# Expert layer: every expert on every token, against each expert on the tokens that were sorted to it in DRAM

## The diff under test

A new phase takes the place of the old one, in both calls. It works on two halves of 2048 tokens. For each half it normalises and routes the tokens, counts for each expert how many tokens chose it, and gives every (token, choice) pair a row in a DRAM buffer in which each expert's rows are contiguous and begin on a multiple of 512; 4096 pairs fill at most 15 tiles of 512 rows. GpSimd scatters the normalised rows there by indirect DMA (128 rows each), and SyncE reads the tiles back, with the weights and biases of the expert that owns each tile, whose number is read from SBUF at run time. TensorE transposes the rows to channels, runs the unit, transposes the output back, and SyncE stores it to a second buffer. GpSimd gathers each token's two output rows, VectorE weighs and adds them, and TensorE transposes the sum back to channels. The shared network runs on the eight chunks as before, four of them before the tiles and four behind them. The weights of each tile are loaded and split anew. The state-space layer ahead of the first call also writes zeros to the row buffers.

The core of the diff (the routing arithmetic, the normalisation and the removed phase are left out):

```diff
+HALF_TOK = TOK // 2
+TILES = 2 * HALF_TOK // CH + N_EXP - 1
+HALF_CH = NCH // 2
+GROUPS = HALF_TOK // P
+
+
+def moe_phase(nc, name, X, K, w, xs_dram, ys_dram):
...
+    RING = 4
+    RAWS = 3
+    ROWS = 6
+    OUTS = 3
+    NT2 = 2 * TILES
+    UNITS = NT2 + NCH
+    HEAD = HALF_CH
+    R = 15
...
+            def load_weights(n):
+                q = n + 1
+                after(sp, s["w_lo"], q - RAWS + 1)
+                e = expert_of(n)
+                sp.dma_start(raw[q % RAWS][:], w["moe_w"][bass.ds(e + 1, 1), :, :].rearrange("o p c -> (o p) c")).then_inc(raw_loaded[q % RAWS], 16)
+
+            def load_rows(n):
+                a, j = n // TILES, n % TILES
+                after(sp, s["tx_in"], n - ROWS + 1)
+                after(sp, s["y_kept"], n - ROWS + 1)
+                e = expert_of(n)
+                sp.dma_start(bt[n % ROWS][:], w["moe_bias_e"][bass.ds(e + 1, 1), :, :].rearrange("o p c -> (o p) c")).then_inc(rows_loaded[n % ROWS], 16)
+                if j == 0:
+                    sp.wait_ge(scattered[a], 2 * GROUPS * 16)
+                sp.dma_start(rows[n % ROWS][:], xs_dram[a][j * CH:(j + 1) * CH, :].rearrange("(u p) d -> p u d", p=P)).then_inc(rows_loaded[n % ROWS], 16)
+
+            def store(n):
+                a, j = n // TILES, n % TILES
+                sp.wait_ge(s["yt"], n + 1)
+                sp.dma_start(ys_dram[a][j * CH:(j + 1) * CH, :].rearrange("(u p) d -> p u d", p=P), yt[n % OUTS][:]).then_inc(stored[a][n % OUTS], 16)
...
+            for n in range(5):
+                load_weights(n)
+            for n in range(ROWS):
+                load_rows(n)
+            for n in range(NT2):
+                if n + 5 < NT2:
+                    load_weights(n + 5)
+                if n >= 1:
+                    store(n - 1)
+                if n + ROWS < NT2:
+                    load_rows(n + ROWS)
+            store(NT2 - 1)
...
+            def rows_to_channels(n):
+                pe.wait_ge(rows_loaded[n % ROWS], 32 * (n // ROWS + 1))
+                if n == 0:
+                    pe.wait_ge(s["route"], 2 * R)
+                after(pe, s["tx_hi"], n)
+                after(pe, s["tx_lo"], n)
+                for u in range(SUB):
+                    m = pe.transpose(bank_p[0][:, u * P:(u + 1) * P], rows[n % ROWS][:, u, :], K["ident"][:])
+                m.then_inc(s["tx_in"], 1)
...
+            def outputs_to_rows(n):
+                pe.wait_ge(s["y_kept"], n + 1)
+                after(pe, s["yt"], n)
+                if n == 0:
+                    pe.wait_ge(s["lg"], NCH)
+                after(pe, s["mixed_added"], len([c for c in range(NCH) if MIX_AT[c] < n + HEAD + 1]))
+                for u in range(SUB):
+                    m = pe.transpose(bank_p[1][:, u * P:(u + 1) * P], y[n % 2][:, u * P:(u + 1) * P], K["ident"][:])
+                m.then_inc(s["y_back"], 1)
...
+            up(0)
+            ranks(0)
+            for c in (4, 5):
+                to_tokens(c)
+            up(1)
+            down(0)
+            for c in (4, 5):
+                from_tokens(c)
+            up(2)
+            down(1)
+            for c in (6, 7):
+                logits(c - 2)
+                to_tokens(c)
+            up(3)
+            down(2)
+            for c in (6, 7):
+                from_tokens(c)
+            down(3)
+            for c in (6, 7):
+                logits(c)
+            ranks(1)
+            for n in range(2):
+                rows_to_channels(n)
+            up(HEAD)
+            for g in range(HEAD, UNITS):
+                n = tile_of(g)
+                if g + 1 < UNITS:
+                    up(g + 1)
+                if n + 2 < NT2:
+                    rows_to_channels(n + 2)
+                if 1 <= n <= NT2:
+                    outputs_to_rows(n - 1)
+                for c in range(NCH):
+                    if MIX_AT[c] == g:
+                        mixed_to_channels(c)
...
+            def split_high(n):
+                q = n + 1
+                to = Wsh if n < 0 else Wt[n % RING]
+                act.wait_ge(raw_loaded[q % RAWS], 16 * (q // RAWS + 1))
+                if n >= RING:
+                    act.wait_ge(s["down"], n - RING + HEAD + 1)
+                act.activation(to[:, 0, :], raw[q % RAWS][:], ACT.Copy).then_inc(s["w_hi"], 1)
...
+            for n in range(3):
+                split_high(n)
+            gate(1)
+            for n in range(2):
+                high(n)
+            gelus(HEAD)
+            for g in range(HEAD, UNITS):
+                n = tile_of(g)
+                if g + 1 < UNITS:
+                    gelus(g + 1)
+                if n + 2 < NT2:
+                    high(n + 2)
+                if n + 3 < NT2:
+                    split_high(n + 3)
+                if n < NT2:
+                    keep_y(n)
...
+            def split(n):
+                q = n + 1
+                to = Wsh if n < 0 else Wt[n % RING]
+                dve.wait_ge(s["w_hi"], q + 1)
+                dve.tensor_tensor(to[:, 1, :], raw[q % RAWS][:], to[:, 0, :].bitcast(F32), ALU.subtract).then_inc(s["w_lo"], 1)
...
+            def mix(c):
+                a, i = c // HALF_CH, c % HALF_CH
+                dve.wait_ge(gathered[c % 2], 2 * SUB * 16 * (c // 2 + 1))
+                dve.wait_ge(s["route"], (a + 1) * R)
+                after(dve, s["mixed_back"], c)
+                for u in range(SUB):
+                    m = dve.tensor_scalar(mixed[:, u, :], got[c % 2][:, u, 0, :], wt[a][:, 0, i * SUB + u:i * SUB + u + 1], None, ALU.mult)
+                m.then_inc(s["mixing"], 1)
+                dve.wait_ge(s["mixing"], 6 + c + 1)
+                for u in range(SUB):
+                    m = dve.scalar_tensor_tensor(mixed[:, u, :], got[c % 2][:, u, 1, :], wt[a][:, 1, i * SUB + u:i * SUB + u + 1], mixed[:, u, :], ALU.mult, ALU.add)
+                m.then_inc(s["mixed"], 1)
...
+            choose(1)
+            place(1)
+            for n in range(3):
+                split(n)
+            for n in range(2):
+                low_rows(n)
+            hidden_low(HEAD)
+            for g in range(HEAD, UNITS):
+                n = tile_of(g)
+                if g + 1 < UNITS:
+                    hidden_low(g + 1)
+                if n + 2 < NT2:
+                    low_rows(n + 2)
+                if 1 <= n <= NT2:
+                    keep_rows(n - 1)
+                if n + 3 < NT2:
+                    split(n + 3)
+                for c in range(NCH):
+                    if MIX_AT[c] == g:
+                        mix(c)
+                        add_mixed(c)
...
+            def scatter(a, u):
+                if u == 0:
+                    pool.wait_ge(s["slots"], a + 1)
+                if u % SUB == 0:
+                    pool.wait_ge(s["xt"], a * HALF_CH + u // SUB + 1)
+                for k in range(2):
+                    pool.indirect_dma_start(xs_dram[a], bass.IndirectOffsetOnAxis(slot_i[a][:, k, u:u + 1], 0), xt[a][:, u, :], None).then_inc(scattered[a], 16)
+
+            def gather(c):
+                a, i = c // HALF_CH, c % HALF_CH
+                if i == 0:
+                    for q in range(OUTS):
+                        pool.wait_ge(stored[a][q], 16 * stores_of(a, q))
+                after(pool, s["mixed"], c - 1)
+                for u in range(SUB):
+                    for k in range(2):
+                        at = slot_i[a][:, k, i * SUB + u:i * SUB + u + 1]
+                        pool.indirect_dma_start(got[c % 2][:, u, k, :], None, ys_dram[a], bass.IndirectOffsetOnAxis(at, 0)).then_inc(gathered[c % 2], 16)
+
+            for c in range(HALF_CH):
+                power(c)
+            for u in range(GROUPS):
+                scatter(0, u)
+                if u % SUB == SUB - 1:
+                    power(HALF_CH + u // SUB)
+            for u in range(GROUPS):
+                scatter(1, u)
+            for c in range(NCH):
+                gather(c)
...
+            for part in unused_rows:
+                blocks = part.rearrange("(q p i) d -> q p (i d)", q=TILES, p=P)
+                for q in range(TILES):
+                    sp.dma_start(blocks[q], X[:, TOK:TOK + CH]).then_inc(s["rows_cleared"], 16)
+            sp.wait_ge(s["rows_cleared"], 2 * TILES * 16)
```

More of the change, by code:

```diff
@@ L156, in ffn_phase @@
         rw = ph.sb("rw", [P, N_EXP])
         rb = ph.sb("rb", [P, N_EXP])
[L158 to L166, removed]
+        tri = ph.sb("tri", [P, P])
@@ new lines, in moe_phase @@
+        seg = ph.sb("seg", [P, N_EXP * GROUPS])
+        tab = ph.sb("tab", [P, N_EXP + 4 + TILES])
+        x_stat = ph.sb("x_stat", [P, SUB, 6])
+        x_mv = [ph.sb(f"x_mv{i}", [P, SUB, 2]) for i in range(2)]
+        x_var = [ph.sb(f"x_var{i}", [P, SUB]) for i in range(2)]
+        x_rsd = [ph.sb(f"x_rsd{i}", [P, SUB]) for i in range(2)]
+        x_off = [ph.sb(f"x_off{i}", [P, SUB]) for i in range(2)]
+        xt = [ph.sb(f"xt{a}", [P, GROUPS, D]) for a in range(2)]
```

(249 more changed lines are left out.)

428 lines of the change are left out of this document (173 added, 255 removed).

## What the kernel has to compute

```python
logits = xf @ router_w.T + router_b
routing = jax.nn.softmax(logits, axis=-1)
sel_w, sel_idx = jax.lax.top_k(routing, TOP_K)          # 2 of 8 experts
sel_w = sel_w / sel_w.sum(axis=-1, keepdims=True)
comb = jnp.zeros_like(routing).at[jnp.arange(U)[:, None], sel_idx].set(sel_w)
shared_out = _ffn(xf, shared_w1, shared_b1, shared_w2, shared_b2)
def body(acc, params):
    w1, b1, w2, b2, we = params
    return (acc + we[:, None] * _ffn(xf, w1, b1, w2, b2), None)
acc, _ = jax.lax.scan(body, jnp.zeros_like(shared_out), (spec_w1, spec_b1, spec_w2, spec_b2, comb.T))
return (shared_out + acc).reshape(B, T, D)
```

## The kernel as it stood

| | before |
|---|---|
| time, median of 3 runs | 3388.9 us (3383.41 to 3391.12) |
| the profiled execution's own time | 3388.24 us |
| its span | 3386.2 us |
| TensorE matmul busy | 2917.6 us (86%) |
| ScalarE busy | 2109.5 us (62%) |
| VectorE busy | 1989.9 us (59%) |
| GpSimd busy | 951.2 us (28%) |
| bytes moved by DMA | 109.32 MB |

### Its profile

The page is one execution under the profiler, slowest core; times in us unless marked ns, Lnnn a source line. Parts: engine busy times, 40 slices in busy tenths (PEclk is TensorE's granted clock), DMA queues, the critical chain, the costliest instruction groups (busy, mean ns, idle before and its releaser), DMA issues. The chain is left out here.

```text
span 3386.2 us, 49179 instructions
## 1 busy us (share of the span) xinstructions
PE 2917.6 (86%) x13620; PEld 1758.5 (52%) x13620; DVE 1989.9 (59%) x3853; ACT 2109.5 (62%) x3472; POOL 951.2 (28%) x1032
## 2 busy tenths in 40 slices
PE   5888878999988669999994899998749999968887
PEld 3666656888853435445441688885412222215445
DVE  2666667676754457777764766675832333236667
ACT  4656547888851126666662788885339999954335
POOL 2556553444421002122120344442210000003214
PEclk8999988999986869999996899998769999987898
DMA  1000001000013412121213100000111111120000
GB/s 57 1 1 1 1 21 44 1 1 0 0 35 94 120 36 52 48 60 42 65 26 74 46 1 1 0 0 17 64 61 38 41 46 44 40 61 11 8 6 25
DMA packets 50491, 109.32 MB, mean 32 GB/s; under 512 B 9417, under 2 KB 12362, under 8 KB 49946
## 3 DMA queue, kind: packets, MB, share of 16 engines
q1 hardware_dynamic: 50330, 107.55, 11.4%
HBM read 69.97 MB, written 33.82 MB: 31 GB/s over the span
## 5 line engine op out<-in xcount | busy, mean ns | idle before, releaser
L2046 ACT ACTIVATE attnas_PT<-attnas_ST 128x1024 f32<-128x1024 f32 x512 | 471.3, 1136 | 20.9 <-PE attnas_ST L1993 20.9
L1578 ACT ACTIVATE attnbs_PT<-attnbs_bank_b 128x512 f32<-128x512 f32 (+3 forms) x768 | 331.5, 498 | 187.5 <-PE attnbs_bank_b L1498 180.4
L1488 PE MATMUL attnbs_bank_a<-attnb_KA,attnb_QA 120*128 120x512 f32 (+3 forms) x768 | 278.0, 396 | 59.6 <-DVEq L1624 43.7
L1596 DVE CUSTOM_DVE_ANT_0 attnbs_masked<-attnbs_bank_a,attnbs_mask 128x384 f32<-128x384 f32 (+3 forms) x512 | 231.9, 488 | 113.4 <-PE attnbs_bank_a L1488 95.2
L2004 PE MATMUL attnas_O<-attnas_PT,attnas_VA 128*32 128x512 f32 x2048 | 274.4, 608 | 8.7 <-DVE attnas_sums L2060 7.8
L1498 PE MATMUL attnbs_bank_b<-attnb_QA,attnb_KA 122*128 122x512 f32 (+3 forms) x768 | 266.7, 384 | 16.3 <-DMA attnb_QA<-attnbs_nmT 15.6
L1993 PE MATMUL attnas_ST<-attna_QA,attna_KA 32*128 32x512 f32 x1024 | 213.9, 500 | 38.6 <-DMA attnas_sel<-in_sel_b 36.9
L1993 PEld LDWEIGHTS attnas_ST<-attna_QA,attna_KA 32*128 32x128 f32 x1024 | 88.9, 183 | 298.3 <-ACT attnas_PT L2046 244.2
L1658 POOL TENSOR_SCALAR_AFFINE_SELECT attnbs_PT<-attnbs_PT 128x256 f32<-128x256 f32 x256 | 103.5, 407 | 468.5 <-ACT attnbs_PT L1578 464.3
L396 ACT ACTIVATE moe_a_h<-moe_a_bank_h,moe_a_b 128x512 f32<-128x512 f32 x292 | 210.1, 719 | 37.7 <-PE moe_a_bank_h L139 37.5
L396 ACT ACTIVATE moe_b_h<-moe_b_bank_h,moe_b_b 128x512 f32<-128x512 f32 x292 | 210.8, 722 | 35.2 <-PE moe_b_bank_h L139 35.0
(11 more groups left out here) (444 smaller groups left out, 6876.2 us busy)
## 6 DMA issues: line engine op xcount, KB each, us to landing
attnb_QA<-attnb_rel SPq DMA_DIRECT2D x16, 768.0 KB
attna_QA<-attna_q SPq DMA_DIRECT2D x128, 64.0 KB
attnb_rel<-attnbr_rows SPq DMA_DIRECT2D x16, 384.0 KB, 3.0
attnb_QA<-attnb_q SPq DMA_DIRECT2D x96, 64.0 KB
attnb_KA<-attnb_k SPq DMA_DIRECT2D x96, 64.0 KB
moe_a_raw<-in_ffn_w SPq DMA_DIRECT2D x18, 256.0 KB, 3.2
moe_b_raw<-in_ffn_w SPq DMA_DIRECT2D x18, 256.0 KB, 3.1
attnb_o<-attnbs_sums SPq DMA_DIRECT2D x68, 64.0 KB
```

The lines of the kernel that those rows point to most:

```text
L1488: pe.matmul(bank[:, 0:m1 - m0], QA[p][0:ROWS_A, g, nt * P:(nt + 1) * P], KA[p][0:ROWS_A, g, m0:m1], start=True, stop=True).then_inc(s["til ...
L1578: act.activation(PT[q % PT_RING][:, g, 0:width], bank_b[u % RING_B][:, 0:width], ACT.Exp).then_inc(s["exp"], 1)
L1596: dve.tensor_tensor_reduce(masked[at % RING_A][:, 0:width], bank_a[at % RING_A][:, 0:width], mask[:, CH - width:], 1.0, -3e38, ALU.add, AL ...
L2046: act.activation(PT[u % RING][:, 2 * pr:2 * pr + 2, :], ST[bank_of[u, pr]][:], ACT.Exp).then_inc(s["exp"], 1)
```

## Timing with the edit

Run time went down by 3.1%.

The changed kernel takes 3283.89 us (median of 4 runs, 3281.3 to 3284.69) against 3388.41 us: ratio 0.9692, 95% interval [0.9675, 0.9709], 104.5 us less. The span of its profiled execution is 3282.9 us. It is faster, by two thirds of the 158 us that were forecast.

A forecast was written before the change was run, and what follows sets the result against it. TensorE was taken to bound the expert phases: 125 us head + 252 us for 34 units + 30 us tail = 407 us a phase, 78 us less, twice, giving 3230 us, range 3130 to 3330 us.

The forecast's parts named there:

- the 158 us that were forecast: Whole kernel: predicted saving, from 3388.41 us to 3230 us, as 78 us less in each of two expert phases.
- a head of 125: Before the first tile: normalisation and routing of both halves, 64 indirect scatters, first rows read back; estimated 125 us.
- 30 us of tail: Phase end: last 32 gathers start only when the last tile is stored; about 30 us remain exposed.
- 34 units are 252 us: Main loop of each phase: 34 units, TensorE staying the limit at about 7.4 us each, 252 us.
- TensorE is the limit: Unit in the main loop: TensorE about 7.4 us, against ScalarE 6.8 us and VectorE 5.5 us.
- the forecast's slower case: GpSimd in head and tail: transfers over 4 us add about 90 us each, ending near 3500 us; slower 0.11.

## Afterwards

### Why the prediction was right in direction and range, and too hopeful in size

The main cause of the gain is the number of units: 38 units of 512 rows by one network in each phase, not 73. With the row buffers enlarged so that a phase has 72 units, and nothing else changed, the kernel took 3787.2 us, 399 us more than before the change. A unit became dearer (7.35 us against 6.36) and the phase got a head and a tail; 34 tiles fewer in each phase pay for both.

- Forecast: a phase of 407 us, made of a head of 125, 34 units at 7.4 us (252 us) and 30 us of tail, against 485 us before. Measured in the first phase: head 121, loop 279, tail 35 us.
- The step that failed is "34 units are 252 us". It took every unit as steady and gave no time to the four mixes inside the loop of each phase, the places where the gathered rows of a chunk are weighed, added and transposed back. Three units, one of them with a mix, took 31.07 us (781.08 to 812.15 us, by the output bias passes) against 3 x 7.35 = 22.05 us: 9 us for a mix, and 34 us for the four of the first phase. TensorE's queue had the transposes of the sum ahead of the unit's down matmuls, VectorE's queue had the weighing at the end of the unit, and TensorE stood 6.9 us; then the granted clock was 0.54 and the 12 down matmuls took 5.2 us, not 2.8. With the weighing one unit ahead and the transposes behind the down matmuls, the same work took 3226.5 us, 57 us less than the changed kernel. With the weighing ahead alone it took 3260.8 us, since a shared PSUM bank still held TensorE for 4 us.
- The loop came out only 27 us over its 252, since a smaller error went the other way: the last four units, which run the shared network and bring no tile, were priced at 7.4 us each and took 20 us together (877.5 to 897.6 us). The first unit, some 5 us longer than a steady one, takes part of that back.
- The price of a steady unit was right, 7.35 us against 7.4, for a reason only half right. The forecast said that TensorE is the limit, with eight transposes at up to 0.273 us each. The eight take 0.8 us, and TensorE waits 0.6 us in nearly every unit for VectorE's low part of the next tile's rows. VectorE makes that behind the low part of the last hidden values, which waits for the last of ScalarE's eight GELUs, and ScalarE then waits 0.6 us before the next unit's first GELU. So TensorE and ScalarE are each some 0.6 us short of full, and by the trace the ring through all three engines sets the step; no run tested that.
- The head came out near its forecast, 121 against 125 us, partly by luck: the 125 us were an estimate without terms, and it put 64 indirect scatters ahead of the first tile, where 32 stand; the other 32 start at 607.6 us and run beside the tiles. An indirect transfer, which no row had priced, proved cheap: GpSimd issues one every 1.26 us (32 in 40 us), far from the 4 us of the forecast's slower case. That case does not add up as written: 90 us in each head and each tail of two phases are 360 us on 3230, which is 3590 and not 3500. That scatters stand between GpSimd's power operations for the second half's normalisation was right, but worth only 13 us: with these operations issued early the first tile started at 605.9 and not 619.1 us, and the kernel took 3255.2 us, 29 us less. The forecast took the whole head as serial. The trace shows the last scatter of the first half issued at 583.2 us and its rows first read at 611.9, behind the second half's routing, which these rows do not need; no run tested an earlier start.
- On the latency of such a transfer: the Trainium skill, "DMA: Bandwidth & Descriptors", section "Anatomy of one DMA — SWDGE (gpsimd) path", gives about 2.0 us fixed plus bytes / 436e3 (in us) for one DMA that GpSimd issues, an estimate of 2.15 us for the 64 KB of a scatter. The trace has a median of 2.2 us from issue to landing and agrees, though that latency is not the interval at which they were issued.
- The tail was 5 us longer than forecast. The 32 gathers of the second half start at 887.3 us, behind the last store, and run one every 1.25 us to 927.4 us; the last unit ends near 898 us.
- The sum: head 4 us better than forecast, loop 27 worse, tail 5 worse, and 3.4 us in place of 1.0 between the phase's last add and the next layer: 78 + 4 - 27 - 5 - 2 = 48 us, where 47 were measured in the first phase.
- Not explained: the two phases give 93 of the 104.5 us. The attention layer between them, whose code is the same, took 857 us and not 870 (857 to 862 in all five kernels with the new phase), and the layers behind lost 2.5 us. Most of the 13 us lie in that layer's score loop (from its first score matmul to its last product, 586 us before and 575 after); no experiment was made on the cause. The forecast had priced the phases alone, so some 11 us of the gain are luck to it. It is luck in part, too, that the kernel with both reorderings comes within 4 us of the 3230 that were forecast: its two phases saved 153 us, which alone make an estimate of 3236. Their 408 us each are close to the forecast's 407, but with errors in head, loop and tail that cancel.

The zeros that are written to the row buffers during the state-space layer cost nothing that can be seen: the expert phase begins at 498.0 us, before the change at 498.2.

### What to carry to other kernels

When a change cuts the number of equal steps, price the steady step by its busiest engine, and then look for what happens in only some steps: there each engine's queue order decides, and one wait in front of the main matmuls costs more than the work it waits for. Put the consumer of a late result behind the independent work of the step and its producer a step ahead; check also which buffer the consumer shares, since a second wait can stand behind the first. A sort through DRAM pays when the work that it saves is clearly more than its head, its tail and what each unit costs more; here the machinery cost 205 us a phase and the saved tiles gave back 252.

### What the runs showed of the hardware

An indirect transfer of 128 rows of 512 bytes costs GpSimd about 0.95 us and comes every 1.25 to 1.26 us, for gathers as for scatters (a few take 1.4 to 1.9 us); the start of the last gathers in the changed kernel:

```profile
887.34 0.94 POOL L775 DMA_INDIRECT moe_a_got<-moe_ys,moe_a_slot_i  x1 [71.15 <-DMA moe_ys<-moe_a_yt]
888.59 0.94 POOL L775 DMA_INDIRECT moe_a_got<-moe_ys,moe_a_slot_i  x1 [0.30 <-issue]
889.84 0.94 POOL L775 DMA_INDIRECT moe_a_got<-moe_ys,moe_a_slot_i  x1 [0.30 <-issue]
```

After a wait of 6.9 us, TensorE's matmuls of 512 columns started every 0.43 us in place of 0.23, at a granted clock of 0.54 (the lower of its two levels, 1.2 GHz, against 2.4); this stop thus cost about a third more than its length. With the weighing one unit ahead the wait was 4.0 us, and the matmuls behind it started every 0.43 us again (granted clock 0.50 from 774 to 780 us). The wait of 0.6 us in each steady unit left the clock at 1.00. The Trainium skill, "TensorE: Matmul & The Clock Gate", section "Part 1: The HAM clock gate", states that the array runs at half rate when it has been idle and at the full rate when it has been busy; the trace agrees, with 0.52 over the 12 matmuls behind the stop (775.7 to 781.0 us) and 1.00 from 782 us.
